# A four-layer graph network with a recurrent layer: TensorE's wait per gate bank instead of per unit

**Profiler page.** One profiled execution on the slowest core, in us unless ns is written; L12 is line 12 of the kernel. 1 busy time (PEld: TensorE's weight loads), 2 busy tenths in 40 slices (PEclk: granted clock), 3 DMA queues, 4 the chain that ended last, 5 costly groups with the idle time before them and its releaser, 6 DMA issues. The chain is left out here.

```text
span 2808.2 us, 38649 instructions
## 1 busy us (share of the span) xinstructions
PE 2612.4 (93%) x13989; PEld 2210.5 (79%) x13989; DVE 2070.2 (74%) x3537; ACT 1535.2 (55%) x2473; POOL 459.3 (16%) x260
## 2 busy tenths in 40 slices
PE   7689999799999998999999998998989898999988
PEld 7578887799999996888887876777868687878744
DVE  8767666567777756776756866878797877787877
ACT  2674554646666555343444344767776675444456
POOL 2100011100011003233301421001101102213420
PEclk9999999799999999999999999999999999999999
DMA  9545444412222327986677774101112217877626
GB/s 375 169 153 183 168 156 141 161 46 76 76 76 91 91 74 244 321 277 232 227 264 264 261 257 154 48 33 51 53 44 55 80 30 224 312 265 246 216 105 255
DMA packets 306973, 460.20 MB, mean 164 GB/s; under 512 B 18496, under 2 KB 143456, under 8 KB 303584
## 3 DMA queue, kind: packets, MB, share of 16 engines
q1 hardware_dynamic: 303328, 445.23, 47.1%
q10 hardware_dynamic: 3456, 12.58, 1.1%
HBM read 369.51 MB, written 88.23 MB: 163 GB/s over the span
## 5 line engine op out<-in xcount | busy, mean ns | idle before, releaser
L1248 PE MATMUL l_acc<-l_a_hi,l_g_hi 128*128 128x512 f32 x1344 | 526.9, 392 | 15.4 <-DVE l_g_lo L1162 15.4
L1248 PE MATMUL l_acc<-l_a_lo,l_g_hi 128*128 128x512 f32 x1344 | 524.3, 390 | 0.0
L1248 PE MATMUL l_acc<-l_a_hi,l_g_lo 128*128 128x512 f32 x1344 | 524.1, 390 | 0.0
L1689 PE MATMUL n_acc<-n_hb,n_p 128*128 128x129 f32 x4096 | 472.5, 276 | 24.8 <-DVE n_p L1615 19.6
L1689 PEld LDWEIGHTS n_acc<-n_hb,n_p 128*128 128x128 f32 x4096 | 464.5, 192 | 28.9 <-issue 15.2
L1081 ACT ACTIVATE l_a_hi<-ring_a 128x1024 fp32r<-128x1024 f32 x168 | 178.1, 1060 | 475.6 <-PE l_acc L1248 453.1
L1615 DVE SCALAR_TENSOR_TENSOR n_p<-ring_a,n_cols,c_mT 128x2048 f32<-128x2048 f32 x128 | 296.9, 2346 | 92.1 <-ACT ring_a L1578 73.7
L1044 POOL TENSOR_TENSOR ring_h<-ring_h 128x512 f32<-128x512 f32 x120 | 230.7, 1927 | 762.7 <-DMA ring_h<-h 344.9
L1159 DVE TENSOR_TENSOR l_a_lo<-ring_a,l_a_hi 128x1024 fp32r<-128x1024 f32 x168 | 229.0, 1363 | 159.7 <-ACT l_a_hi L1081 159.5
L2319 ACT ACTIVATE r_gate<-r_ps,r_bias 128x512 f32<-128x512 f32 (+2 forms) x504 | 296.2, 642 | 79.8 <-PE r_ps L2491 57.0
L1248 PEld LDWEIGHTS l_acc<-l_a_hi,l_g_hi 128*128 128x128 f32 x1344 | 253.2, 188 | 70.2 <-issue 12.1
(11 more groups left out here) (266 smaller groups left out, 4334.4 us busy)
## 6 DMA issues: line engine op xcount, KB each, us to landing
ring_a<-in_adjT_dram SPq DMA_DIRECT2D x288, 512.0 KB, 4.4
ring_h<-h SPq DMA_DIRECT2D x192, 256.0 KB, 4.9
ring_h<-h2b SPq DMA_DIRECT2D x96, 256.0 KB, 4.7
l_raw<-in_rows_dram SPq DMA_DIRECT2D x64, 256.0 KB, 3.0
l_raw<-in_adjT_dram SPq DMA_DIRECT2D x64, 256.0 KB, 3.8
x_ends<-x SPq DMA_DIRECT2D x16, 1024.0 KB, 8.9
x<-x_ends SPq DMA_DIRECT2D x16, 1024.0 KB, 7.2
l_xt<-in_x_dram SPq DMA_DIRECT2D x30, 512.0 KB, 3.5
```

Source lines behind the costliest of these rows:

```text
L1248: last = pe.matmul(acc[:, i], lhs[:, g % RING, b * D:(b + 1) * D], rhs[:, g % RING, cc * CW:(cc + 1) * CW], start=(j == 0 and lhs is g_hi ...
L1689: last = pe.matmul(acc[:, k, o:o + D + 1], pr[:, j % DEPTH, t * P:(t + 1) * P], hb[:, b.par, j], start=(j == 0 and o == 0), stop=(j == T - 1),
```

**Timings so far.**

| what | value |
|---|---|
| median of 3 runs | 2810.01 us (2806.87 to 2811.84) |
| profiled execution: its time, its span | 2810.04 us, 2808.2 us |
| PE busy over the span | 2612.4 us (93%) |
| DVE busy over the span | 2070.2 us (74%) |
| ACT busy over the span | 1535.2 us (55%) |
| the third pair of streams, 2040 to 2190 us: PE, DVE, ACT busy | 134.47, 123.10, 106.89 of 150.00 us |
| matmuls on the gate banks: first and last start | 1747.9 us, 2339.8 us |

**Reference program.**

```python
def _lstm_last(Wih, Whh, bih, bhh, xs):          # xs [windows, p, 128]
    bias = bih + bhh
    def step(carry, x_t):
        h, c = carry
        g = x_t @ Wih.T + h @ Whh.T + bias
        i, f, gg, o = jnp.split(g, 4, axis=-1)
        c = sigmoid(f) * c + sigmoid(i) * tanh(gg)
        h = sigmoid(o) * tanh(c)
        return ((h, c), None)
    ...
for p in range(1, MAX_SKIP + 1):
    wins = h[:, :nw * p, :].reshape(Bv * nw, p, Hd)
    last = _lstm_last(Wih[p - 1], Whh[p - 1], bih[p - 1], bhh[p - 1], wins)
    h = h.at[:, idx, :].set(last.reshape(Bv, nw, Hd))
```

**Change tried.** One wait ahead of all of a unit's x products, for every activation of the same stream's unit ahead, becomes one wait per gate, for the activation of that same gate in the unit ahead. Gate 1 has no such wait where the unit ahead has no gate 1. Units whose `kept` is below their `length` (the second set of p = 3) wait for all activations as before, now once per gate. Nothing else is changed.

```diff
+            def bank_read(n, g):
+
+                if units[n].kept < units[n].length:
+                    return before[n]
+                return before[n - 1] + gates[n - 1].index(g) + 1
+
...
-                if n == 0:
-                    if later(i):
-                        pe.wait_ge(x_done, i * 2 - 1 + k)
-                else:
-                    pe.wait_ge(activated[k], i * NG + before[n])
+                if n == 0 and later(i):
+                    pe.wait_ge(x_done, i * 2 - 1 + k)
                 for g in gates[n]:
+                    if n and g in gates[n - 1]:
+                        pe.wait_ge(activated[k], i * NG + bank_read(n, g))
                     for m, (w, h) in enumerate(x_parts):
```

**After the run.** Run time stayed within half a per cent, up by 0.21%.

The changed kernel is slower by a little: 2817.63 us (22 runs, 2815.16 to 2821.29) against 2812.53 us (22 runs, 2806.67 to 2817.65) for the kernel before. The ratio is 1.0021, with a 95% interval of 1.0015 to 1.0027, about 5 us.

The account below looks back on a forecast made before the run. The prediction took TensorE, held up by waits for ScalarE's gate activations, to bound the recurrent stage. It kept 18 us of 27.0 us idle time and priced added waits at nothing: 2810 - 18 = 2792 us, range 2779 to 2805 us.

Parts of the forecast that it names:

- The step that failed: Recurrent stage: TensorE busiest, held up mostly in first steps; its x products' 27.0 us idle (25 waits) is the pool.
- the hint: Recurrent stage, 1908.89 activation group: the output gate came late because it waited 0.57 us for a state.
- The local reading: Two x-product waits, near 1908.49 and at 1912.23: 0.9 us lost at the first; nearly all idle time goes at the second.
- The deduction: Recurrent stage: long or repeated waits and h products' 10.0 us wait leave about two thirds of 27.0 us, 18 us.
- the strongest way to the other side: H products' state wait takes back all gain; about 400 added waits cost 0.02 us each: 2818 us; chance of slower 0.03.

**Why the prediction was wrong.**

**The main cause.** The change let TensorE run ahead in runs of first steps whose pace VectorE sets, and VectorE released the later products at the same moment as before: 43.0 us after the pair's first state in either kernel. So the gain was nothing: from stream 1's state of unit 0 to that of unit 6 the kernel before took 39.52, 39.46 and 39.46 us in the last three pairs, the changed one 39.53, 39.47 and 39.47. TensorE's lead only turned its short idle times into longer ones (in the second pair 2.84 us in place of 1.59 ahead of unit 7's h products, and 2.39 us ahead of unit 9's, in place of 0.23 there and 1.40 some 4 us earlier). Behind them it ran at half clock, in units where TensorE's own time counts: in unit 7 in two of three pairs, where the kernel before never did in its profile, and in unit 9 in all three, where the kernel before did in two. That cost 0.85, 2.13 and 2.73 us in three pairs, 5.7 us together, against about 5 us in the medians. With redundant matmuls put into these idle times, and everything else of the change kept, the kernel took 2812.64 us in place of 2817.63, and each of those stretches took 25.28 us at a granted clock of 1.00. The kernel before took 25.23 us there in the one of these pairs in which its granted clock was 1.00, so the changed order by itself neither gains nor costs time in these units.

**The step that failed** is the first: that TensorE is the busiest engine of the stage, held up in first steps because ScalarE is left behind, so that whatever TensorE gains there ends the kernel earlier by as much. TensorE is the busiest over the stage, but not in the stretch where the change acts: in 15 us of it in the second pair of the kernel before VectorE was busy for 14.44 us, ScalarE for 13.88 and TensorE for 10.12. That could be read from the windows of the kernel before. The prediction had even noted the hint, an output gate that waited 0.57 us for a state, and took ScalarE for the end of the chain, where ScalarE was itself waiting for VectorE. When 0.47 us was cut from each group of VectorE's layer-norm statistics, five groups to a run, the runs got 1.85 us shorter in both kernels alike: four of the five paid in full, and at the fifth VectorE then waited for ScalarE.

**The local reading was right.** The prediction read two idle times of TensorE in the second pair, 0.9 us and a shorter one, and said that both would go. Both are gone, and TensorE's waits of its x products for activations fell from 27.0 to 17.6 us. What was wrong is that local idle time was added up as if it were time of the kernel.

**The deduction was of the wrong size.** The prediction let the waits that stay and the h products' own waits take back a third of the gain. The h products' waits for the state's low part grew from 12.7 to 25.3 us, and another 5.8 us came up for the state of an earlier unit: 18.4 us more, about twice the 9.4 us by which the x products' waits shrank. The prediction named this as the strongest way to the other side, at 2818 us, near the 2817.6 measured. Its first half came true, that these waits take back the whole gain; the nearness is luck, for the 8 us on top were to come from about 400 added waits at 0.02 us each. The diff adds 38 waits in each of eight streams, 304 in all, and no run shows a price for one: in the later steps, which hold many of them, nothing lags (71.92, 72.21 and 65.90 us against 72.00, 72.26 and 65.93). The trace shows 93 more instructions (38,742 against 38,649), all of them ALU_OP on TensorE's queue. The loss came from the clock, which the prediction did not price.

The Trainium skill, page "TensorE: Matmul & The Clock Gate", section "HAM oscillation — how this bites in real kernels", describes waits for a DMA between bursts of matmuls, behind which TensorE is throttled and starts the next burst slow. The trace agrees that a burst behind a pause can be slow, though the pause here is a wait for VectorE and the slow matmuls of unit 7 began 1.6 us into the burst: matmuls of 512 columns started 0.23 us apart ahead of the 2.84 us of idle time and 0.43 us apart soon after it, the two levels of 2.4 and 1.2 GHz.

**What stays open.** A half-clock stretch does not follow every long idle time: in the changed kernel's fourth pair 2.83 us ahead of unit 7 left the clock at full, and the 2.38 us ahead of unit 9 did not. Nor does it need one: the kernel before ran unit 9 at half clock in its second and third pairs behind shorter pauses, and in the fourth pair the same order of work did so in one execution (27.18 us from unit 6 to unit 9) and not in another (25.23). Why one pause is followed by it and another not, no run shows. By its profile the filled kernel's stage should have been some 2 us shorter than that of the kernel before, but its median was the same within 0.9992 to 1.0014. How the cost splits over many executions was not measured.

**What to carry to other kernels.**

Before an idle time of the busiest engine is counted as a gain, ask which engine is full in that very stretch, and follow the wait one releaser further: ScalarE was waiting for VectorE, and a looser wait on TensorE only moved the idle time to the next thing that VectorE delivers. A relaxed wait can even cost: several short pauses became fewer, longer ones, and TensorE then ran part of its own busy stretch at half clock. To tell such a loss from the cost of the waits themselves, fill the pause with redundant matmuls and look at the granted clock and the time between fixed marks.

**What was not expected of the hardware.**

A longer pause of TensorE could be dear: units 7 to 9 of a pair took 25.23 us (the kernel before) or 25.28 us (the changed one with redundant matmuls) at a granted clock of 1.00 and up to 29.55 us with half-clock stretches, 4.3 us more in one pair, where the whole measured difference is 5.1 us. Redundant matmuls in two pauses per pair (12 ahead of unit 7's h products and 24 shorter ones ahead of unit 9's, a few of TensorE's microseconds) made the changed kernel faster by 5 us.
